# Projecting values straight to rows for two head groups at once, with contexts in five half slots

## The diff under test

The weights of V for two neighbouring key/value heads are prepared together, in two slots of two 128-row blocks each (`va`, `vb`), in every second unit. The new step `rows_v` takes a tile of 128 tokens of the normalised input as the stationary operand and 256 columns of these weights as the moving one, so that V comes out with tokens on the partitions for both heads; ScalarE and VectorE split it from the ring's bank into a `V_high` and `V_low` that hold two heads. The transposes of V, the copy `VT` and its semaphore are gone. Unit 0's eight `rows_v` stand ahead of the units; of the other pairs four stand at the end of the odd unit before (`LAST_P`) and four in the even unit's first part (`FIRST_P`). The contexts have five slots of 512 tokens in place of eight halves, and ScalarE waits for the output that read a slot before it writes there. The base weights lie in the slots `o0` to `o3`, and GpSimd waits for their last use before it writes output weights there. Most letter patterns have another order.

```diff
-FIRST = "X F X T S T S T V S T V S V O O V"
-EARLY = "T S F T S T V S V S T O O V V"
+FIRST = "T F V O S S S T S T T V O V V"
+FIRST_P = "F P P T S O T T V S T V S P V S O P V"
+EARLY = "S T T F V S T V S S T O O V V"
 ...
-LATE = "T T T S S F V T V T V T O V T V T S S O V T V V V"
-LAST = "T F T T V F V T V T V S T O V S T V S T V S V O V F V P P"
+LATE = "S T T T S F V T V T V O V T T V T S S O V T V V V"
+LAST = "T F T T V F V T V T V S T O V S T V S T V S V O V F V"
+LAST_P = "T F T T V F V P T V P T V P S T O V P S T V S T V S V O V F V"
 ...
-        V_high = sb("V_high", [P, NT, P], f32r)
+        V_high = sb("V_high", [P, 2, NT, P], f32r)
 ...
-        ctx_high = sb("ctx_high", [P, REP, TOKENS], f32r)
+        ctx_high = sb("ctx_high", [P, CONTEXTS, HALF], f32r)
 ...
+                if w[0] == "o":
+                    before = ("output", u - 1, int(w[1]) // 2, NT - 1) if u else ("lora_b", STARTED[1], NT - 1)
 ...
-            def value_copy(u, w, c):
-                ...
-                copy(VT[:, half(c)], place(("project", u, w, c))).then_inc(v_copied, 1)
+            def value_high(u, t):
+                need = ring_number["rows_v", u, t]
                 if seen.new(ring_full, need):
                     act.wait_ge(ring_full, need)
+                copy(V_high[:, :, t, :], value_rows(u, t)).then_inc(v_high, 1)
 ...
+                at, before = CONTEXT[u, h, c]
+                if before:
+
+                    need = ring_number["output", before[0], before[1] // 2, 4 * before[2] + 3]
+                    if seen.new(ring_full, need):
+                        act.wait_ge(ring_full, need)
+                copy(ctx_high[:, at, :], ctx_f[:, :]).then_inc(ctx_high_done, 1)
 ...
+            def value_low(u, t):
+                if seen.new(v_high, value_number[u, t]):
+                    dve.wait_ge(v_high, value_number[u, t])
+                nc.vector.tensor_tensor(out=V_low[:, :, t, :], in0=value_rows(u, t), in1=V_high[:, :, t, :].bitcast(f32),
+                                        op=ALU.subtract).then_inc(v_low, 1)
 ...
-            def turn_v(u, n):
-                ...
-                    mm = nc.tensor.transpose(turned_place(step)[:, t * P:(t + 1) * P], VT[:, at], ident[:, :])
-                mm.then_inc(turned, 1)
+            def rows_v(u, t):
+                ...
+                take_ring(step)
+                ...
+                tile, slots = slice(t * P, (t + 1) * P), (WEIGHTS.index("va"), WEIGHTS.index("vb"))
+                product(place(step)[:, 0:2 * P],
+                        [(both(xnT_high, xnT_low, slice(None), k, tile),
+                          both(W_high, W_low, slice(None), slots[k // 2], slice(k % 2 * 2 * P, (k % 2 + 1) * 2 * P)))
+                         for k in range(KT)]).then_inc(ring_full, 1)
```

More of the change, by code:

```diff
@@ L66, in unit @@
     for h in range(REP):
-        early = FIRST if h == 0 else THIRD if h + 1 == REP else EARLY
-        for c, pattern in ((0, early), (1, LATE if h + 1 < REP else LAST)):
+        first, final = (FIRST, LAST_P) if u % 2 else (FIRST_P, LAST)
+        early = first if h == 0 else THIRD if h + 1 == REP else EARLY
+        for c, pattern in ((0, early), (1, LATE if h + 1 < REP else final)):
             n = 4 * (c + 1)
@@ L75, in unit @@
                 scores = [] if last else [("scores", u + 1, 0, i) for i in range(4)]
+            values = []
+            if u % 2 == 0 and u and (h, c) == (0, 0):
+                values = [("rows_v", u, t) for t in range(4, NT)]
+            elif u % 2 and not last and (h, c) == (REP - 1, 1):
+                values = [("rows_v", u + 1, t) for t in range(4)]
             of = {"T": [("turn", u, h, c, j) for j in range(n)], "V": [("values", u, h, c, j) for j in range(n)],
                   "S": scores, "F": projected[2 * h + c], "O": outputs[2 * h + c],
-                  "P": [] if last else [("project", u + 1, "v", n) for n in range(2)],
-                  "X": [("turn_v", u, n) for n in range(2)]}
+                  "P": values}
             for letter in pattern.split():
@@ L105, in tensor_order @@
                 steps += [("base", b, t), ("lora_b", b, t)]
-    steps += [("project", 0, w, c) for w in ("k", "q0", "v") for c in range(2)]
+    steps += [("project", 0, w, c) for w in ("k", "q0") for c in range(2)]
+    steps += [("rows_v", 0, t) for t in range(NT)]
     steps += [("scores", 0, 0, i) for i in range(4)]
@@ L116, in weight_order @@
     for u in range(UNITS):
-        order[u] = [(u, w) if w[0] == "o" else (u + 1, w) for w in PREPARED if w[0] == "o" or u + 1 < UNITS]
+        order[u] = [(u, w) if w[0] == "o" else (u + 1, w) for w in (PREPARED if u else PREPARED_FIRST)
+                    if w[0] == "o" or u + 1 < UNITS and (w[0] != "v" or u % 2)]
     return order
@@ L125, in length @@
         return 0.18 * (step[3] + 1)
-    return {"project": 2.8, "values": 0.7, "output": 1.4, "lora_a": 1.4, "base": 3.2, "lora_b": 0.7}.get(kind, 0.44)
+    return {"project": 2.8, "values": 0.7, "output": 1.4, "lora_a": 1.4, "base": 3.2, "lora_b": 0.7, "rows_v": 1.4}.get(kind, 0.44)
 def begins(steps):
@@ L160, in weights_due @@
     at = begins(steps)
-    began = [at[steps.index(("turn_v", u, 0))] for u in range(UNITS)]
+    began = [at[steps.index(("turn", u, 0, 0, 0))] for u in range(UNITS)]
     due = [[] for _ in at]
@@ L170, in ring_places @@
 def ring_places(steps):
-    size = {"project": 1, "output": 1, "lora_a": 1, "base": 1}
+    size = {"project": 1, "output": 1, "lora_a": 1, "base": 1, "rows_v": 1}
     held, places, at = [None] * RING, {}, 0
@@ L187, in ring_places, with context_places @@
     return places | {s: places["base", *s[1:]] for s in steps if s[0] == "lora_b"}
+def context_places():
+    free, held, places = list(range(CONTEXTS)), [], {}
+    stood = dict.fromkeys(free)
+    for part in range(UNITS * 2 * REP):
+        u, h, c = part // (2 * REP), part % (2 * REP) // 2, part % 2
+        done = [x for x in held if 2 * REP * (x[0] + x[1] // 2) + 4 * (1 - x[1] // 2) + 1 + 2 * x[2] <= part]
+        for x in done:
+            held.remove(x)
+            free.append(places[x][0])
+            stood[places[x][0]] = x
+        at = free.pop(0)
+        places[u, h, c] = (at, stood[at])
+        held.append((u, h, c))
+    return places
 class Seen:
@@ L215, in numbers @@
         return {s: n + 1 for n, s in enumerate(s for s in STEPS if s[0] in kinds)}
-    TURNED = ("turn", "turn_v", "turn_x", "turn_hidden")
-    ring_number = numbers("project", "scores", "output", "lora_a", "lora_b")
+    TURNED = ("turn", "turn_x", "turn_hidden")
+    CONTEXT = context_places()
+    ring_number = numbers("project", "scores", "output", "lora_a", "lora_b", "rows_v")
     turn_number = numbers(*TURNED)
@@ L222, in build_program @@
     a_number = numbers("lora_a")
-    rope_number = {s[1:]: n + 1 for n, s in enumerate(s for s in STEPS if s[0] == "project" and s[2] != "v")}
-    value_number = {s[1:]: n + 1 for n, s in enumerate(s for s in STEPS if s[0] == "project" and s[2] == "v")}
+    rope_number = {s[1:]: n for s, n in numbers("project").items()}
+    value_number = {s[1:]: n for s, n in numbers("rows_v").items()}
     head_number = {s[1:4]: n + 1 for n, s in enumerate(s for s in STEPS if s[0] == "values" and s[4] == 4 * s[3] + 3)}
     weight_number = {uw: n for n, uw in enumerate(uw for of in weight_order().values() for uw in of)}
-    columns = {"k": (qw_k, scales_k, 1, 0), "v": (qw_v, scales_v, 1, 0)}
+    columns = {"k": (qw_k, scales_k, 1, 0)}
     columns |= {f"q{h}": (qw_q, scales_q, REP, h) for h in range(REP)}
@@ L282, in build_program @@
         O_ps = ctx.enter_context(nc.psum_tensor("O_ps", [P, HALF], f32))
-        lin_high = ctx_high[:, :, :].rearrange("p a b -> p (a b)")
-        lin_low = ctx_low[:, :, :].rearrange("p a b -> p (a b)")
-        LIN = {"ar": (0, KT * AR), "b": (TOKENS + HALF, HID), "base": (KT * HID, KT * HID)}
+        ctx_high_row = ctx_high[:, :, :].rearrange("p a b -> p (a b)")
+        ctx_low_row = ctx_low[:, :, :].rearrange("p a b -> p (a b)")
+        LIN = ("ar", "b", "base")
         RAW = {"base": 0, "b": KT * HID, "ar": KT * HID + HID}
@@ L314, in hidden_place @@
             else:
-                places = lin_high[:, TOKENS:TOKENS + HALF], lin_low[:, TOKENS:TOKENS + HALF]
+                places = ctx_high[:, 4, :], ctx_low[:, 4, :]
             return [ap.rearrange("p (t n) -> p t n", t=4) for ap in places]
-        VT = probs[:, prob_at[4]:prob_at[4] + TOKENS]
         xn_parked = [nc.dram_tensor(f"xn_parked{n}", (P, KT, TOKENS), f32, kind="Internal").ap() for n in range(2)]
@@ L335, in build_program @@
         exp_done = sem("exp_done")
-        v_copied = sem("v_copied")
+        v_high = sem("v_high")
+        v_low = sem("v_low")
         pt_high = sem("pt_high")
@@ L383, in weight_source, with value_source @@
                     s.rearrange("(a k) n -> a k n", a=1)[:, :, at].to_broadcast([P, KT, P]))
+        def value_source(u, w):
```

(93 more changed lines are left out.)

34 lines of the change are left out of this document (14 added, 20 removed).

## The computation

```python
def attn(xn):      # 32 query heads, 8 key/value heads, head size 128
    w = (qw - 8) * repeat(scales, 128, axis=0)        # for each of wq, wk, wv, wo
    q, k, v = heads(xn @ wq), heads(xn @ wk), heads(xn @ wv)
    q, k = rope(q), rope(k)
    k, v = repeat(k, 4, axis=1), repeat(v, 4, axis=1)
    p = softmax(where(causal, q @ k.T / sqrt(128), min))
    return merge(p @ v) @ wo

def ffn(xn):       # base layer and 8 low-rank experts of rank 16, the best 2 of a token used
    combine = normalised top 2 of softmax(xn @ W_router.T)
    return xn @ W_base.T + b_base + (((xn @ A.T) * combine) @ B) * 2.0

xn = layernorm(x)
return x + attn(xn) + ffn(xn)
```

## The kernel as it stood

| | |
|---|---|
| time, median of 3 runs | 2129.5 us (2128.65 to 2131.18) |
| profiled execution: its own time, its span | 2131.67 us, 2129.9 us |
| TensorE busy | 2105.0 us, 99%, 11434 matmuls and transposes |
| TensorE weight loads busy | 1795.9 us, 84% |
| VectorE busy | 1505.2 us, 71% |
| ScalarE busy | 1016.2 us, 48% |
| GpSimd busy | 1217.4 us, 57% |
| DMA | 145.84 MB, mean 68 GB/s |
| granted TensorE clock | 0.998 of full speed |

### Profiler output for the unedited kernel

The page is one execution under the profiler, slowest core; times in us unless marked ns, Lnnn a source line. Parts: engine busy times, 40 slices in busy tenths (PEclk is TensorE's granted clock), DMA queues, the critical chain, the costliest instruction groups (busy, mean ns, idle before and its releaser), DMA issues.

```text
span 2129.9 us, 31143 instructions
## 1 busy us (share of the span) xinstructions
PE 2105.0 (99%) x11434; PEld 1795.9 (84%) x11436; DVE 1505.2 (71%) x3024; ACT 1016.2 (48%) x2199; POOL 1217.4 (57%) x1117
## 2 busy tenths in 40 slices
PE   8999999999999999999999999999999999999999
PEld 6888888888888888888888888888888888888887
DVE  6767676776767777676776767677676767767676
ACT  3145454544545455454554545454454545445453
POOL 2656565665655565565665656556565655656532
PEclk9999999999999999999999999999999999999999
DMA  6522222231323222221353423123222223212112
GB/s 216 158 42 67 49 68 55 59 70 43 69 53 72 55 54 61 55 70 44 70 145 85 109 55 66 44 60 80 45 67 45 69 55 60 70 44 66 46 40 55
DMA packets 169112, 145.84 MB, mean 68 GB/s; under 512 B 26368, under 2 KB 125440, under 8 KB 168448
## 3 DMA queue, kind: packets, MB, share of 16 engines
q1 hardware_dynamic: 165504, 137.80, 26.9%
q0 software_dynamic: 2112, 4.19, 0.6%
q10 hardware_dynamic: 1344, 1.85, 0.3%
HBM read 133.06 MB, written 10.75 MB: 68 GB/s over the span
## 4 chain that ended last, share of the span: by engine, by line
PE 94%; DVE 5%; issue 0%; DMA 0%; ACT 0%; SPq 0%
PE ring L1067 44%; PE ring L1196 19%; PE O_ps L1067 19%; PE turned L1207 11%; DVE rope L944 1%; DVE rope L943 1%; DVE rope L945 1%; DVE PT_low L876 1%; DVE stats L832 0%; DMA Y<-in_x 0%; PE turned L1177 0%; PE turned L1117 0%; DVE xnT_low L876 0%; DVE probs L863 0%; DVE Y L929 0%
## 5 line engine op out<-in xcount | busy, mean ns | idle before, releaser
L692 ACT ACTIVATE PT_high<-turned 128x512 fp32r<-128x512 f32 (+3 forms) x771 | 370.5, 489 | 585.7 <-PE turned L1207 566.5
L746 ACT ACTIVATE probs<-probs,negmax 128x128 f32<-128x128 f32 (+7 forms) x512 | 397.1, 776 | 262.4 <-DVE negmax L954 250.5
L876 DVE TENSOR_TENSOR PT_low<-turned,PT_high 128x512 fp32r<-128x512 f32 (+3 forms) x771 | 426.6, 555 | 96.0 <-ACT PT_high L692 87.0
L954 DVE CUSTOM_DVE_ANT_0 probs<-ring,mask_row 128x128 f32<-128x128 f32 (+7 forms) x512 | 384.0, 750 | 65.7 <-PE ring L1196 58.9
L1207 PE MATMUL turned<-ident,probs 128*128 128x128 f32 x2304 | 361.2, 273 | 0.9 <-ACT probs L746 0.9
L637 POOL TENSOR_TENSOR rope<-rope 128x512 f32<-128x512 f32 x160 | 206.8, 1293 | 237.9 <-DVE rope L945 236.8
L651 POOL TENSOR_TENSOR ctx_low<-ctx_f,ctx_high 128x512 fp32r<-128x512 f32 x128 | 165.6, 1294 | 280.6 <-ACT ctx_high L692 280.6
L1207 PEld LDWEIGHTS turned<-ident,probs 128*128 128x128 f32 x2304 | 276.9, 140 | 45.9 <-ACT probs L746 1.2
L1067 PE MATMUL ring<-xnT_high,W_high 128*128 128x512 f32 x768 | 302.9, 394 | 0.0
L1067 PE MATMUL ring<-xnT_low,W_high 128*128 128x512 f32 x768 | 299.9, 390 | 0.0
L1067 PE MATMUL ring<-xnT_high,W_low 128*128 128x512 f32 x768 | 299.7, 390 | 0.0
(11 more groups left out here) (110 smaller groups left out, 3618.4 us busy)
## 6 DMA issues: line engine op xcount, KB each, us to landing
R_sb<-row_sums SPq DMA_DIRECT2D x128, 256.0 KB, 4.0
raw<-in_qw_q SPq DMA_DIRECT2D x64, 256.0 KB, 4.5
scl<-in_scales_q SPq DMA_DIRECT2D x64, 256.0 KB, 8.6
raw<-in_qw_o SPq DMA_DIRECT2D x64, 256.0 KB, 4.1
scl<-in_scales_o SPq DMA_DIRECT2D x64, 256.0 KB, 4.4
raw<-in_qw_k SPq DMA_DIRECT2D x16, 256.0 KB, 4.3
scl<-in_scales_k SPq DMA_DIRECT2D x16, 256.0 KB, 5.5
raw<-in_qw_v SPq DMA_DIRECT2D x16, 256.0 KB, 4.5
```

Source lines behind the costliest of these rows:

```text
L692: return nc.scalar.activation(dst, src, ACT.Copy)
L746: nc.scalar.activation(probs[:, at], probs[:, at], ACT.Exp, bias=negmax[:, i:i + 1], scale=-1.0, accum_out=sums[:, i:i + 1]).then_inc(exp_ ...
L876: nc.vector.tensor_tensor(out=dst, in0=src, in1=high.bitcast(f32), op=ALU.subtract).then_inc(pt_low, 1)
L954: nc.vector.tensor_tensor_reduce(probs[:, prob_at[i]:prob_at[i] + n], score_place(u, h, i), mask_row[:, TOKENS - n:TOKENS], -1.0, -MASKED, ...
```

## Expected

TensorE, busy 99%, was taken to bound the kernel. Pairs of units falling from 12.7 to 11.2 us gain about 11 us, or 9; saved waits and new ones may offset each other: 2120 us, between 2112 and 2128.

## Measured

Run time went down by 1.1%.

The kernel became faster: 2107.31 us (median of 4 runs, 2106.36 to 2108.06) against 2130.34 us before in the same comparison (2128.65 to 2131.52). The ratio is 0.9892 with a 95% interval of 0.9875 to 0.9909, a gain of 23.0 us. The prediction was 2120 us with a range of 2112 to 2128: the direction was right, and the gain was more than twice the 9.5 us that it meant.

The account below looks back on a forecast made before the run.

Parts of the forecast that it names:

- The sum of the path: TensorE's V projections and turns: a pair of units falls from 12.7 to 11.2 us, eight pairs gain about 11 or 9 us.
- The step that failed: TensorE's waits, 11.3 us in 19 places: a part possibly saved at units' first values, new unit 0 waits possibly costing as much.
- may save part of the 11.3 us: First values of a unit no longer wait for turned V, which may save part of TensorE's 11.3 us.
- new waits in unit 0 may cost as much: Unit 0: new waits may cost as much as the part of 11.3 us saved at the first values.
- The way to slower that was named: Ring slots of 64 row projections: held by ScalarE and VectorE queues, 18 us on top, 2138 us; chance of slower 0.09.
- five half slots would suffice: Context slots: five halves are enough if an output pair is issued before its slot is rewritten; no size given.

## Afterwards

### Why the prediction fell short

**The main cause.** The change is worth 23 us, and about half of it is the value path that the prediction had counted, with the new start of the units that goes with it: with these two alone the kernel took 2119.06 us, 10.5 us under the kernel before. The rest is the order of TensorE's other steps. With the four row projections at the end of an odd unit put back behind the last values, the changed kernel took 2113.29 us, 6.0 us more; with the old orders of the second and third head's first half and of the second halves of the first three heads, 2112.25 us, 4.9 us more; with both, 2119.06 us. 10.5 + 6.0 + 4.9 = 21.4 us of the 23.0; the medians of the kernel before, which differ by 0.7 us between the comparisons, take up part of what is left.

**The sum of the path was about right.** The prediction took 11 us, or 9 with a matmul of 256 columns at 0.12 us: the eight transposes of V per unit go, and 96 matmuls of 256 columns replace 48 of 512 in a pair of units. The timeline after has 0.119 and 0.228 us for the two sizes; with these and 0.105 us for a transpose the same sum gives 9.6 us. Putting eight idle transposes back into each unit cost 11.7 us, close to the 13.4 us that 128 of them take at 0.105 us; a wait in the odd units took nearly 2 us in. That the 10.5 us measured come so near is in part luck: they hold what the new start of the units gains and loses as well, among it 3.6 us of listed waits for the low part of q0 that the kernel before did not have, and no run shows the path's sum by itself.

**The step that failed: the order of the steps had no term.** TensorE was listed as waiting 11.3 us, in 19 places, for VectorE's split of turned probabilities. The prediction held that the first values, which no longer wait for turned V, "may save part of the 11.3 us", that "new waits in unit 0 may cost as much", and let the two cancel. So it gave the reordering nothing, though the diff exchanges nearly every pattern; the runs show 11.8 us for it, from 2119.06 to 2107.31 us. It erred on three points.

- It connected the 11.3 us with the first values of a unit, which waited for turned V. Of the 19 waits 16, with 10.1 us, stand in the last part of a unit: the split of a turned block queues behind three rope operations on VectorE, about 2.1 us, and TensorE loses 0.8 to 0.9 us. The row projections in `LAST_P` stand just there and fill the time. The waits fell from 19 places to 12, and with the four row projections moved to the unit's end they were 19 again, and the kernel 6.0 us slower. By the code, the old projection could not have stood there: its copy `VT` lay over probabilities that the last turns still read, while the new one writes to `V_high` itself.
- It looked for waits in TensorE's own list alone. The old first halves of the second and third head let scores run into a ring bank that VectorE's rope still read. That shows as 32 waits of the weight loads, 10.4 us in all, when the old orders are put back, and not in TensorE's list. The old orders cost 4.9 us; by an estimate of 0.15 us from one such place, these waits are most of it, and the order of the second halves is in it too.
- It did not ask what the removed work had covered. The value projections and turns of V stood between q0's projection and the first scores. With the new path and all the patterns in the old order the kernel took 2169.79 us, 40 us more than before, as TensorE waited 3.8 us in each of eight odd units for the rope of q0, 30.5 us in all, and its clock fell behind such waits. The new first part hides this with outputs and values, save 3.7 us in all. So the direction hung on the pattern as much as on the path.

**The way to slower that was named did not come.** The row projections' ring slots, released by ScalarE and VectorE in order, were said to cost up to 18 us. In the timeline after, steps follow a row projection without a gap, and TensorE's list of waits names none for `V_low`, whose write frees the slot. A way to slower did exist, and it was at the start of the odd units.

**Context slots and base weights.** That five half slots would suffice, and that the base weights' new place costs nothing that can be seen, fits TensorE's list of waits, which names neither; no run changed them alone.

The old value path with the new orders took 2158.37 us, 28.6 us more than before, with 27.2 us of waits for the row maximum: there the sequence of steps gives scores a ring bank that the scores just ahead of them have filled. The new orders are not better by themselves; they fit this path and the banks that it leaves.

### What to carry to other kernels

When an in-order engine is 99% busy and a diff changes the order of its steps, the order is a term of the sum: find for each listed wait the step that could be moved into it, and look through the weight loads' waits too: here 32 of them, 10.4 us in all, were hidden in TensorE's own list behind the matmuls that ran. When work is taken away, ask what latency it covered; here a path that is worth 10.5 us with a new start of the units lost 40 us with all the old orders. Work that became movable, because it no longer shares a buffer, can fill a wait: moving it was worth 6.0 us here. And where buffers are handed out in the order of the steps, a new order also changes which buffer a step waits for.

### What the runs showed of the hardware

With the new path in the old order, a wait of TensorE was followed by a lower clock. Stretches of that run around the wait of 3.81 us that ended at 1028.10 us (length, busy time of TensorE, its weight loads, VectorE, ScalarE and GpSimd with their instructions, granted clock, DMA share, GB/s):

```profile
1020.00:1023.60 3.60, 3.60 (x17) 2.97 (x17) 2.07 (x3) 0.00 (x0) 0.77 (x2) 1.00 0.00 0
1028.20:1029.20 1.00, 1.00 (x8) 0.99 (x9) 0.00 (x0) 0.00 (x0) 1.00 (x1) 1.00 0.52 98
1029.20:1032.60 3.40, 3.40 (x14) 3.21 (x12) 2.32 (x6) 2.20 (x5) 3.15 (x4) 0.50 0.68 145
1032.70:1040.00 7.30, 7.30 (x40) 6.33 (x39) 4.01 (x8) 3.65 (x7) 3.84 (x4) 1.00 0.56 95
```

The granted clock was still full for the first microsecond of work after the wait, and half of it, 1.2 of 2.4 GHz, from 1029.20 to 1032.60 us, although TensorE was busy all that time. The Trainium skill (TensorE: Matmul & The Clock Gate, Part 1) describes these two levels and a fall after idle time; the run agrees. Here the price landed on the work behind the wait. Over the whole run the mean clock was 0.988 against 0.998 before. Its profiled span is 55.3 us longer than that of the run that differs from it in the start of the units alone (2172.5 against 2117.2 us). 26.9 us of that are listed waits for Q_low (30.5 against 3.6 us), and 9.4 us are waits for the row maximum and the rope (5.0 and 4.4 us) that only this run lists. By an estimate from the mean clocks, at most (0.998 - 0.988) x 2172.5 = 22 us are the clock's, and the 19 us that are left lie within that.

The transposes of the probabilities have a mean duration of 273 ns in the profile before and after, and twelve in a row start 0.103 to 0.105 us apart: a sum by durations would have put the 128 removed transposes at 35 us instead of the 11.7 us that they cost when put back.
